# Narrow-head attention: context products of two macro-steps in every second step, four tiles of exponentials

## What was changed

The products of macro-steps `e - 3` and `e - 2` are made one right after the other in every step whose `e - 2` is odd; in the other steps none are made. The exponentials have four tiles in place of three; the score banks stay three.

```diff
     RINGS = 3
+    KEPT = 4
...
-        PT = [s.sbuf(f"PT{i}", [P, 4, BANK], F32) for i in range(RINGS)]
+        PT = [s.sbuf(f"PT{i}", [P, 4, BANK], F32) for i in range(KEPT)]
...
-                    block_ = PT[e % RINGS][:, :, 0:P]
+                    block_ = PT[e % KEPT][:, :, 0:P]
...
-                                     PT[e % RINGS][:, r, 0:width], start=(j == 0), stop=(j == HALF * half + 3))
+                                     PT[e % KEPT][:, r, 0:width], start=(j == 0), stop=(j == HALF * half + 3))
...
-                if 0 <= e - PV_LAG < N:
+                if 0 <= e - PV_LAG < N and (e - PV_LAG) % 2 == 1:
+                    products(e - PV_LAG - 1)
                     products(e - PV_LAG)
...
-                    if e >= RINGS:
-                        act.wait_ge(pv_done, e - RINGS + 1)
+                    if e >= KEPT:
+                        act.wait_ge(pv_done, e - KEPT + 1)
...
-                        act.activation(PT[e % RINGS][:, r, 0:width], st[n % RINGS][:, 0:width], ACT.Exp)\
+                        act.activation(PT[e % KEPT][:, r, 0:width], st[n % RINGS][:, 0:width], ACT.Exp)\
```

## The computation

```python
q, k, v = (split_heads(lora_linear(x, ...)) for each of q, k, v)     # 16 heads of 8
scores = jnp.einsum('bhqd,bhkd->bhqk', q, k) / jnp.sqrt(jnp.float32(HEAD_DIM))
scores = jnp.where(causal, scores, -jnp.inf)
attn = jax.nn.softmax(scores, axis=-1)
ctx = jnp.einsum('bhqk,bhkd->bhqd', attn, v)
return lora_linear(ctx, wo, ao, bo)
```

## The kernel as it stood

| what | value |
|---|---|
| time, median of 3 runs | 1362.44 us (1356.86 to 1364.23) |
| the profiled execution's own time, and its span | 1357.57 us, 1355.8 us |
| mean granted TensorE clock | 0.926 of full speed |
| busy: TensorE, VectorE, ScalarE, GpSimd | 83%, 63%, 51%, 22% of the span |
| context products, L1495 | first at 939.9 us, last at 1169.3 us, 83.4 us busy |
| exponentials, L1551 | x384, 163.0 us busy |
| maxima's reductions, L1602 | x160, 137.3 us busy |

### Profiler output for the unedited kernel

The page is one execution under the profiler, slowest core; times in us unless marked ns, Lnnn a source line. Parts: engine busy times, 40 slices in busy tenths (PEclk is TensorE's granted clock), DMA queues, the critical chain, the costliest instruction groups (busy, mean ns, idle before and its releaser), DMA issues. The chain is left out here.

```text
span 1355.8 us, 27290 instructions
## 1 busy us (share of the span) xinstructions
PE 1124.8 (83%) x9227; PEld 716.2 (53%) x9227; DVE 854.3 (63%) x1772; ACT 688.2 (51%) x1577; POOL 292.6 (22%) x304
## 2 busy tenths in 40 slices
PE   5977999999997799999967799667888888541797
PEld 4445766677443576667735688433333332231477
DVE  6975777777397577777743233579888783345243
ACT  2884666666288466666622111245776677420221
POOL 2860000000186000000012200562111121101672
PEclk8998999999999899999986899889999998765799
DMA  4004222320000322232002498121200000040242
GB/s 147 1 12 113 63 64 76 98 75 0 1 1 17 108 64 64 84 99 65 0 0 82 147 282 239 41 35 31 34 2 3 1 2 1 1 116 1 57 90 30
DMA packets 78181, 79.68 MB, mean 59 GB/s; under 512 B 9952, under 2 KB 61072, under 8 KB 77968
## 3 DMA queue, kind: packets, MB, share of 16 engines
q1 hardware_dynamic: 70288, 71.61, 18.8%
q0 software_dynamic: 4352, 5.38, 2.0%
q10 hardware_dynamic: 3456, 1.57, 0.4%
HBM read 34.22 MB, written 7.42 MB: 31 GB/s over the span
## 5 line engine op out<-in xcount | busy, mean ns | idle before, releaser
L609 DVE TENSOR_REDUCE negmax<-score 128x1 f32<-128x128 f32 (+7 forms) x256 | 193.8, 757 | 134.2 <-PE score L555 132.3
L642 ACT ACTIVATE prob<-score,negmax 128x128 f32<-128x128 f32 (+7 forms) x256 | 190.9, 746 | 67.5 <-DVE negmax L609 65.1
L1551 ACT ACTIVATE PT<-st 128x512 f32<-128x512 f32 (+3 forms) x384 | 163.0, 501 | 65.5 <-PE st L1453 63.9
L552 PE MATMUL score<-Ks,Qs 128*128 128x512 f16 (+3 forms) x768 | 171.8, 334 | 24.7 <-DMA Vs<-V 20.9
L397 POOL TENSOR_TENSOR turned<-by_cos,by_sin 128x256 f32<-128x256 f32 x128 | 112.7, 900 | 305.3 <-DVE by_sin L372 303.1
L582 PE MATMUL ctx_ps<-probT,Vs 128*64 128x128 f32 x2304 | 178.4, 283 | 0.0
L566 PE MATMUL probT_ps<-identf,prob 128*128 128x128 f32 x1152 | 171.2, 276 | 0.0
L1602 DVE TENSOR_REDUCE parts<-mx 128x2 f32<-128x1024 f32 (+3 forms) x160 | 137.3, 899 | 25.1 <-PE mx L1434 24.1
L598 ACT COPY probT<-probT_ps 128x128 f32<-128x128 f32 (+2 forms) x192 | 81.5, 424 | 125.1 <-PE probT_ps L566 125.0
L582 PEld LDWEIGHTS ctx_ps<-probT,Vs 128*64 128x64 f32 x2304 | 120.9, 136 | 39.1 <-issue 37.2
L566 PEld LDWEIGHTS probT_ps<-identf,prob 128*128 128x128 f32 x1152 | 124.0, 142 | 14.5 <-issue 2.1
(11 more groups left out here) (283 smaller groups left out, 1769.8 us busy)
## 6 DMA issues: line engine op xcount, KB each, us to landing
w_up<-L_ffn_W SPq DMA_DIRECT2D x48, 256.0 KB, 3.3
Qs<-Qp SPq DMA_DIRECT2D x16, 512.0 KB, 3.2
Qs<-Qp SPq DMA_DIRECT2D x32, 256.0 KB, 4.9
Ks<-Kp SPq DMA_DIRECT2D x16, 512.0 KB, 5.5
Vs<-V SPq DMA_DIRECT2D x16, 512.0 KB, 6.1
w_down<-L_ffn_W SPq DMA_DIRECT2D x24, 256.0 KB, 3.9
w_up<-L_ffn_w SPq DMA_DIRECT2D x8, 256.0 KB, 3.6
w_down<-L_ffn_w SPq DMA_DIRECT2D x8, 256.0 KB, 4.3
```

What stands on the lines that cost most here:

```text
L552: pe.matmul(out[:, k0:k1], Qs[a][:, order, h, i * P:(i + 1) * P], Ks[a][:, h if k_heads > 1 else 0, k0:k1], start=(order == 0), stop=(orde ...
L609: dve.tensor_reduce(negmax[:, n % 4:n % 4 + 1], score[n % 2][:, 0:width[p]], AX_X, ALU.max, negate=True).then_inc(maxed, 1)
L642: act.activation(prob[n % 2][:, 0:width[p]], score[n % 2][:, 0:width[p]], ACT.Exp, bias=negmax[:, n % 4:n % 4 + 1], accum_out=total[:, p % ...
L1551: act.activation(PT[e % RINGS][:, r, 0:width], st[n % RINGS][:, 0:width], ACT.Exp)\
```

## Timing with the edit

Change in run time: +1.9%.

The changed kernel takes 1386.37 us (median of 6 runs, 1383.19 to 1395.26) against 1360.59 us before (median of 6 runs). The ratio is 1.0191, with a 95% interval of 1.0162 to 1.0220: slower by about 26 us, beyond the top of the forecast range. The profiled execution took 1387.43 us with a span of 1385.6 us, 30 us above the span before.

A forecast was written before the change was run, and what follows sets the result against it. No engine was taken as full; with small rings, how long TensorE leaves the other two alone counts. Longer waits of 10 us minus 6 us for fewer entries gave +4 us: 1366 us, range 1349 to 1384.

The forecast's parts named there:

- the double burst starves VectorE and ScalarE: In the attention, two bursts take about 2.0 us, more than either engine's stored work; 13 us, partly hidden, taken as 10 us.
- the pairs with wide products, four of six: In each of the 8 groups, VectorE and ScalarE stand 0.3 to 0.5 us longer there; 32 x 0.4 = 13 us.
- the three (1.83 us): Behind a burst of products, ScalarE was said to live on three score tiles, 3 x 0.609 = 1.83 us.
- the step without products can't win this back: In steps left without products, VectorE and ScalarE are the limit, so the longer waits are not recovered there.
- The gain of 6 us from fewer entries: At context products, 48 of 96 entries go, about 0.24 us each, half on the path: some 6 us less.
- the fourth tile brings nothing: At the exponentials, a fourth tile lets ScalarE run no further ahead, since it waits on scores, not on tiles.

## Afterwards

### Why the prediction was wrong

The main cause of the 26 us: two bursts of context products without a break keep TensorE from the other two engines longer than their stored work lasts (13.4 us), and this pattern also brings TensorE's clock down to half more often (some 13 us). With the two products of a pair set apart in the same step, everything else as changed, the kernel took 1359.29 us, ratio 0.9983 to before.

- **That the double burst starves VectorE and ScalarE** was right. At full clock a group of twelve steps (from its first exponential to that of the next group) went from 28.71 to 30.39 us, 13.4 us over eight groups; the forecast had 10 us for this.
- **"I estimate that VectorE and ScalarE then stand 0.3 to 0.5 us longer in the pairs with wide products, four of six"** was right in sum and wrong in its parts. The step pairs (0,1) to (10,11) changed by +0.20, -0.09, +0.11, +0.42, +0.85 and +0.19 us. With pairs in steps 7, 9, 11 alone a group took 30.27 us, with pairs in 1, 3, 5 alone 28.87 us. The 0.85 us is step 9: its double burst takes 1.92 us in place of 1.06, ScalarE has one score tile stored (0.49 us), not the three (1.83 us) that the forecast gave it, and both engines idle 0.86 us more. The burst that moved there had cost nothing in step 8, which takes 3.48 us with its products in their old place, 3.47 us without and 3.48 us with products of zeros in that place.
- **"the step without products can't win this back"** was wrong in part: steps 2 and 10, which have no products now, took 0.67 and 0.65 us less than before, so that the pairs (2,3) and (10,11), wide ones, came out at -0.09 and +0.19 us.
- **The gain of 6 us from fewer entries** is the term of the sum that failed. TensorE does save it: a double burst takes 1.92 us against 2 x 1.07 = 2.14 us, some 0.2 us a pair. But this lies inside the longer burst, so it only lowers the starvation, whose 13.4 us are net of it; the forecast took it off again. With 13.4 us in place of 10 - 6 = 4 the time would have been about 1374 us, still inside the range. Reading it from "issue" idle was wrong too: that idle rose from 10.9 to 15.8 us between 940 and 1130 us.
- **The clock** was left out, and this put the time outside the range. In the attention TensorE ran at 1.2 GHz for 41.0 us where it had been 6.8 us. After the 13.4 us, 13.2 us are left for it, by the profiled executions. A group with one fall, 3.4 us at half clock, took 32.03 us where its like without took 30.39; by that price the 34.2 us more at half clock would come to some 16 us, an estimate. With products of zeros in the steps that had none, half clock fell to 11.8 us and the unexplained rest to 0.9 us, which ties the two together; that kernel gained no time, since the added work cost 1.80 us a group. The size of this share rests on one profile of each kernel and is less firm than the 13.4 us; that the clock is lower shows in all six runs (mean 0.908 to 0.916, before 0.918 to 0.929), and with the zeros added it was 0.923 to 0.927 in all four.
- **That the fourth tile brings nothing** was right: four tiles alone took 1361.11 us, ratio 0.9995.

What stays open is why the clock falls at one double burst and not at the next alike; of the six falls between 937 and 1155 us three came inside one and three 0.4 to 0.9 us ahead of one. Neither half of the pattern alone brought the many falls: long bursts with filled steps between them kept full clock from 951 us to the last exponential, and steps without products but with the bursts apart kept it from 946 to 1154 us. A few falls come without pairs too: with four tiles and single products in every step the clock stood at half for 18.5 us. The Trainium skill, TensorE: Matmul & The Clock Gate, section Why this matters for your kernels, advises against long idle gaps between bursts of matmuls. The trace does not tie the falls to the longest gaps: before the fall at 976.8 us the longest pause of TensorE in 8 us was 0.48 us, while pauses of 1.14 us (one begins at 1054.2 us) were mostly followed by none. What removed the falls after 951 us was work added to the free steps.

### What to carry to other kernels

Before joining two bursts of TensorE, look up for that very step how much work the other engines have stored when the burst begins: the tiles of the ring that are filled then, not the ring's size. A burst in a step that waits for another engine anyway can be free, and moving it into the next step can make it cost its whole length, as the 0.86 us here. A saving in entries that lies inside the burst must not be counted twice, and the granted clock belongs in the forecast of any change that makes TensorE's work lumpier.

### What the runs showed of the hardware

TensorE's clock can fall to half within a stretch in which it is 84% busy (179.22 us of 214): five times between 937 and 1151 us in the changed kernel, twice with no pause over 0.48 us in the 8 us before. A double burst that normally takes 1.92 us takes 3.08 to 3.21 us around such a fall. With products of zeros added, work of no use, the clock stayed full from 951 us to the last exponential: the kernel whose TensorE was busiest (55.06 us of 60) had no fall there. The second of two joined products of 512 columns costs 0.85 us, the first 1.07 us.
